# Moving the seven-product heads by two, and exponentials and reciprocals of the other heads to an earlier place

**Profile.** How to read it: one execution, slowest core, us unless ns; L and a number is a source line. 1 busy time by engine, 2 the same in 40 slices (tenths; PEclk the granted TensorE clock), 3 DMA queues, 4 the chain that set the end, 5 groups by cost and what they waited for, 6 DMA issues and landing times.

```text
span 835.2 us, 13347 instructions
## 1 busy us (share of the span) xinstructions
PE 820.1 (98%) x4310; PEld 693.1 (83%) x4310; DVE 533.3 (64%) x1301; ACT 453.8 (54%) x1098; POOL 444.1 (53%) x321
## 2 busy tenths in 40 slices
PE   9999999999999999999999999999999999899997
PEld 7788888888888888888888888888888888787876
DVE  5976486934443494747574576776767776656674
ACT  4745364646354564646453666767676764545332
POOL 0187436361625455352712566777767776544365
PEclk9999999999999999999999999999999999999999
DMA  6365769866363628687679897878878788432011
GB/s 251 132 226 200 275 228 351 297 240 219 135 217 133 222 81 279 224 304 282 247 290 292 283 362 243 290 252 289 277 264 286 247 284 281 151 124 64 1 38 64
DMA packets 105827, 186.35 MB, mean 223 GB/s; under 512 B 8480, under 2 KB 50592, under 8 KB 105760
## 3 DMA queue, kind: packets, MB, share of 16 engines
q1 hardware_dynamic: 105760, 185.52, 63.7%
HBM read 114.71 MB, written 70.78 MB: 222 GB/s over the span
## 4 chain that ended last, share of the span: by engine, by line
PE 87%; DVE 6%; ACT 3%; POOL 3%; issue 2%; POOLq 0%; ACTq 0%; DVEq 0%
PE chain L1686 10%; PE chain L1688 10%; PE chain L1687 10%; PE extra L1686 8%; PE extra L1688 7%; PE extra L1687 7%; PE chain L1870 6%; PE chain L1835 5%; PE extra L1914 4%; PE extra L1920 4%; PE extra L1917 4%; PE extra L1847 3%; ACT probs L989 2%; PE extra L1884 2%; PE extra L1890 1%
## 5 line engine op out<-in xcount | busy, mean ns | idle before, releaser
L710 POOL TENSOR_TENSOR w_lo<-w_raw,w_hi 128x1024 fp32r<-128x1024 f32 x33 | 81.9, 2481 | 195.9 <-ACT w_hi L854 195.9
L989 ACT ACTIVATE probs<-probs,neg_max 128x128 f32<-128x128 f32 x256 | 99.4, 391 | 39.1 <-DVE neg_max L1402 38.9
L746 POOL TENSOR_TENSOR probs<-probs,prob_scale 128x512 f32<-128x512 f32 x64 | 66.6, 1040 | 84.5 <-DVE prob_scale L1413 83.1
L854 ACT ACTIVATE w_hi<-w_raw 128x1024 fp32r<-128x1024 f32 x59 | 62.4, 1059 | 70.6 <-PE extra L1688 59.2
L1686 PE MATMUL chain<-t_hi,w_hi 128*128 128x512 f32 x256 | 100.0, 391 | 0.0
L1688 PE MATMUL chain<-t_hi,w_lo 128*128 128x512 f32 x256 | 99.6, 389 | 0.0
L1687 PE MATMUL chain<-t_lo,w_hi 128*128 128x512 f32 x256 | 99.6, 389 | 0.0
L738 POOL TENSOR_TENSOR full_bias<-mask_bias,pos_bias 128x1024 f32<-128x1024 f32 x32 | 76.6, 2393 | 40.8 <-DVE neg_max L1402 20.6
L1686 PE MATMUL extra<-t_hi,w_hi 128*128 128x512 f32 x192 | 74.9, 390 | 0.0
L1687 PE MATMUL extra<-t_lo,w_hi 128*128 128x512 f32 x192 | 74.7, 389 | 0.0
L1688 PE MATMUL extra<-t_hi,w_lo 128*128 128x512 f32 x192 | 74.7, 389 | 0.0
(11 more groups left out here) (219 smaller groups left out, 2067.9 us busy)
## 6 DMA issues: line engine op xcount, KB each, us to landing
w_ring<-wo_scr SPq DMA_DIRECT2D x35, 512.0 KB, 5.8
kT<-k_scr SPq DMA_DIRECT2D x32, 512.0 KB, 4.0
qT<-q_scr SPq DMA_DIRECT2D x32, 512.0 KB, 5.5
v<-v_scr SPq DMA_DIRECT2D x32, 512.0 KB, 4.6
v_scr<-dve_out SPq DMA_DIRECT2D x48, 256.0 KB, 4.2
k_scr<-dve_out SPq DMA_DIRECT2D x48, 256.0 KB, 2.5
q_scr<-dve_out SPq DMA_DIRECT2D x48, 256.0 KB, 4.0
wo_scr<-t_sum SPq DMA_DIRECT2D x20, 512.0 KB, 3.4
```

The costliest lines, as they stand in the source:

```text
L710: pool.tensor_tensor(w_lo[i][:, :], w_from[i][:, :], w_hi[i][:, :].bitcast(F32), ALU.subtract).then_inc(w_lo_made[i], 1)
L989: ins = act.activation(probs[p][:, b, :], probs[p][:, b, :], ACT.Exp, bias=neg_max[:, p, b:b + 1], scale=-1.0, accum_out=sums[:, p, b:b + 1])
```

**Timings so far.**

- median of 3 runs: 836.87 us (836.77 to 836.97)
- the profiled execution: 836.98 us, its span 835.2 us
- PE / PE weight loads busy: 820.1 us (98%) / 693.1 us (83%)
- DVE / ACT / POOL busy: 533.3 us (64%) / 453.8 us (54%) / 444.1 us (53%)
- chain that ended last: PE 87%, DVE 6%, ACT 3%, POOL 3%, issue 2%
- one exponential, `probs` L989, ACT: mean 391 ns, 256 of them
- granted clock: 0.999 of full speed

**Computes.**

```python
def xattn(hidden, ctx, mask, position_bias, ln_weight, w_q, w_k, w_v, w_out):
    x = rmsnorm(hidden, ln_weight)
    h_q, h_k, h_v = (x @ w_q.T), (ctx @ w_k.T), (ctx @ w_v.T)      # each as 32 heads of 128
    score = einsum('bqhd,bkhd->bhqk', h_q, h_k) + position_bias[None]
    score = where(mask, score, -inf)
    score = where(mask, softmax(score, -1), 0.0)
    attn = einsum('bhqk,bkhd->bqhd', score, h_v).reshape(b, lq, H * DH)
    return hidden + attn @ w_out.T

x = x + tanh(g_xattn) * xattn(layernorm(x), ctx, ...)
x = x + tanh(g_ffn) * ffn(layernorm(x))     # a base product plus a top-2 routed low-rank product
```

**Patch.** Three standard turns of two heads now precede the turns by seven (heads 6 to 25 instead of 4 to 23), and three follow, instead of two and four. In standard heads ScalarE makes the exponentials of the second half of head h+2 between the two copies of transposed probabilities, not at the end of the head; VectorE makes the reciprocals that need them at the end of head h, ahead of the adds of the `behind` items, not at the start of head h+1. GpSimd makes the low half of the seventh sum before that of the fourth. The ring's first weights wait for the last standard turn before the turns by seven that used the ring, which is now turn 2, made during turn 3 (heads 6 to 9). The weights of the feed-forward part are split in heads 28, 29, 29, 30, 30 instead of 26 to 30.

```diff
-TURNS = (2, 2, 4, 4, 4, 4, 4, 2, 2, 2, 2)
-BY_SEVEN = range(2, 7)
+TURNS = (2, 2, 2, 4, 4, 4, 4, 4, 2, 2, 2)
+BY_SEVEN = range(3, 8)
 PAIRS = 2
-FIRST_BY_SEVEN = 4
+FIRST_BY_SEVEN = 6
...
+REST_STEPS = (S_P5, S_P6, S_P7, S_P4)
...
+def of_rest(count, i):
+    return len(REST_STEPS) * count + REST_STEPS.index(i) + 1
...
+def in_forms(n):
+    return n % 2 == 0 if n < BY_SEVEN[0] else (n - BY_SEVEN[-1]) % 2 == 0
+
+def last_in_forms(which):
+    return max(n for n in range(BY_SEVEN[0]) if in_forms(n) == which)
...
-    freed_at = {k: done_with(0) if k < 4 else done_with(1) if k in WO_PLACES else 0 for k in range(FORM_PLACES)}
+    freed_at = {k: done_with(last_in_forms(True)) if k < 4 else done_with(last_in_forms(False)) if k in WO_PLACES else 0
+                for k in range(FORM_PLACES)}
...
-            pieces_at[LAST - 1 - C + i] += [("last", i)]
+            pieces_at[LAST - (3, 2, 2, 1, 1)[i]] += [("last", i)]
...
 # load_form, SyncE: the first load of each place of w_ring
                 else:
-                    sp.wait_ge(out_projected, done_with(0))
+                    sp.wait_ge(out_projected, done_with(last_in_forms(True)))
...
 # GpSimd
                 if second:
-                    for i in (S_P4, S_P7):
+                    for i in REST_STEPS[2:]:
                         sum_lo(h - 1, i)
...
 # ScalarE, head h
                 first_half_rounded(h)
+                ahead = 0 < h and h + 2 < H
                 if h + 1 < H:
                     copy_probsT(h + 1, 0)
+                if ahead and not by_seven(h):
+                    exp_scores(h + 2, 1)
+                if h + 1 < H:
                     copy_probsT(h + 1, 1)
                 second_half_rounded(h)
-                if 0 < h and h + 2 < H:
+                if ahead and by_seven(h):
                     exp_scores(h + 2, 1)
...
 # VectorE, head h
-                if 1 < h and h + 1 < H:
+
+                early = 1 if before and before[0][0] == "unit" else 0
+                if summed and h + 1 < H:
                     prob_scales(h + 1, 1)
-
-                early = 1 if before and before[0][0] == "unit" else 0
                 for item in before[:early]:
                     add_out(item)
...
                 first_half_rest(h)
                 if ahead:
                     negate_and_max(h + 2, 1)
+                    if not by_seven(h):
+                        prob_scales(h + 2, 1)
                 for item in behind:
                     add_out(item)
```

More of the change, by code:

```diff
@@ L350, in piece_place @@
                 j = i - FIRST_OF[TURN_OF[i]]
-                if TURN_OF[i] % 2 == 0:
+                if in_forms(TURN_OF[i]):
                     return w_ring[j][:, 0, :].bitcast(F32R), w_ring[j][:, 1, :].bitcast(F32R)
@@ L360, in attn_place @@
             j = h - FIRST_OF[TURN_OF[h]]
-            both = forms if TURN_OF[h] % 2 == 0 else attn_std
+            both = forms if in_forms(TURN_OF[h]) else attn_std
             return both[:, 2 * j, :], both[:, 2 * j + 1, :]
@@ L1016, in attn_rounded @@
                 if TURN_OF[h] == BY_SEVEN[-1] + 1:
-                    act.wait_ge(out_projected, done_with(1))
+                    act.wait_ge(out_projected, done_with(last_in_forms(False)))
                 elif TURN_OF[h] > 1:
@@ L1034, in keep_b12 @@
                 if count > 0:
-                    act.wait_ge(sum_lo_made, of_sum(count - 1, S_P7))
+                    act.wait_ge(sum_lo_made, of_rest(count - 1, S_P7))
                 act.activation(kept_b12[:, :], attended[1][:, :], ACT.Copy).then_inc(blocks_read, 1)
@@ L1433, in sum_p5 @@
                 if count > 0:
-                    dve.wait_ge(sum_lo_made, of_sum(count - 1, S_P4))
+                    dve.wait_ge(sum_lo_made, of_rest(count - 1, S_P4))
                 dve.tensor_tensor(kept_s1[:, :], attended[0][:, :], kept_b12[:, :], ALU.subtract).then_inc(
@@ L1443, in sum_p6 @@
                 if count > 0:
-                    dve.wait_ge(sum_lo_made, of_sum(count - 1, S_P6))
+                    dve.wait_ge(sum_lo_made, of_rest(count - 1, S_P6))
                 dve.scalar_tensor_tensor(out=kept_s2[:, :], in0=attended[1][:, :], scalar=-1.0, in1=kept_s1[:, :],
@@ L1451, in sum_p4 @@
                 dve.wait_ge(sums_made, of_sum(count, S_P6))
-                dve.wait_ge(sum_lo_made, of_sum(count, S_P5))
+                dve.wait_ge(sum_lo_made, of_rest(count, S_P5))
                 dve.scalar_tensor_tensor(out=kept_s1[:, :], in0=kept_s2[:, :], scalar=-1.0, in1=attended[0][:, :],
@@ L1906, in put_unit @@
                 else:
-                    pe.wait_ge(sum_lo_made, of_sum(last_pair, i))
+                    pe.wait_ge(sum_lo_made, of_rest(last_pair, i))
                 todo = list(turn) if turn else []
```

**Effect.** Run time went up by 1.1%.

The changed kernel takes 845.92 us (median of 6 runs, 843.29 to 848.24) against 836.82 us before (836.46 to 837.27): ratio 1.0108, 95% interval 1.0089 to 1.0127. It is slower by 9.1 us, and its runs lie 5 us apart where those of before lie within 0.8 us. They are ordered by the mean granted clock of TensorE: 843.29 us at 1.000, 844.69 and 845.92 at 0.997, 845.93 and 846.99 at 0.995, 848.24 at 0.994. So part of the loss goes with a lower clock, and part is there at full clock: 843.29 is still 6.5 us above before.

What follows compares the result with a forecast made beforehand. The prediction took TensorE to bound the head loop. Its terms, -4.8 + 3.9 + 2.6 + 4.0 = +5.7 us, gave 842.6 us, range 838.8 to 846.0, with slower at 0.82.

Steps and rivals of the forecast that it cites:

- adds behind would wait for exponentials, and TensorE for its bank: Heads 26 to 29: adds stand behind late exponentials; 1.3 us lost in each of 26 and 27, 2.5 in 28, 1.5 in 29.
- head 10 would wait for the ring's first weights: Start of head 10: first weights load only after turn 2's last tile; 5.8 us load against 1.9 us work, +3.9 us once.
- all 4.8 us of the old waits: Late standard heads: four TensorE waits for its bank, behind late reciprocals and tile adds, all taken as gone, -4.8 us.
- one of its two reasons: For the 4.8 us gain in late standard heads: earlier reciprocals, and the first two of these heads no longer carrying backs.
- waits alone make the sum: Whole kernel: the forecast change was summed only from TensorE waits removed and added, -4.8 + 3.9 + 2.6 + 4.0 = +5.7 us.
- The case for the other side: TensorE's queue slack covers the waits behind and the load lands early: 4.8 us go, about 3 return, 835.0 us; faster 0.10.

**Why the prediction was right, and what it left out.**

The main cause of the 9.1 us is one place in VectorE's list: the reciprocals of head h+2 were put ahead of the adds that free the output banks of head h. With the adds put ahead again and all else of the change kept, the kernel took 834.12 us, 11.8 us less than the changed kernel and 0.3% less than the one before.

The forecast was 842.6 us, 838.8 to 846.0. The median of 845.92 us lies 0.1 us below the upper bound and two of the six runs lie above it, so that the range held is luck; the direction and the places of the waits are not.

- That adds behind would wait for exponentials, and TensorE for its bank: right, and nearly in size. About 1.3 us had been forecast in each of heads 26 and 27 and 4.0 us in heads 28 and 29 together; the trace has 2.0 and 0.9, 2.5 and 1.8 us, 7.2 in place of 6.6. Of the 2.0 us in head 26, 1.1 us are a scale that took 1.22 us in place of its usual 0.16; about 0.5 us had been put down for it and the reciprocal. The wait is read off as a race: copy of the probabilities, four exponentials of 0.39 us, reciprocal, add, against two more items of TensorE. With the new order alone in the old turns the kernel took 846.47 us, so this does not hang on the move.
- That head 10 would wait for the ring's first weights: right in mechanism, mis-sized. Forecast 3.9 us from the median landing time of 5.8 us, measured 2.0 us: the load that mattered landed in 4.0 us, and in 3.2 us with the old order, where the wait was 1.2 us. With that wait taken away the median was 1.8 us lower, though the runs overlap.
- That all 4.8 us of the old waits, for the add of a tile whose way was blocked by late reciprocals, would go: nearly right for the whole change, about 1 us stayed, but one of its two reasons wins nothing. The first two late heads were said to be relieved because they no longer carry backs; they are, but the backs move to later heads and the waits with them. With the old order in the moved turns the waits for adds came to 6.4 us, and the kernel took 839.20 us, 2.7 us more than before. With the new order alone in the old turns 2.0 us of them stayed, so it is mainly that order which takes them away.
- That waits alone make the sum: this is the step that failed. The forecast sum was +5.7 us (842.6 us); the waits of the profiled run came to +5.3, the one run at full granted clock shows +6.5 (843.29 us), and the median is +9.1. That +5.3 lies so near +5.7 is in part luck: 1.9 us less at the ring and 0.9 us less at VectorE's sums, which the forecast left out, stand against 0.6 us more behind the exponentials and 1.8 us of short waits for adds that were taken as gone or not foreseen. The rest is TensorE at the lower of its two clock levels behind the longest waits, 3.4 us in the profiled run: after waits of 1.97 and 2.55 us the granted clock was 0.68 and 0.66 over the next 5 us, and products of 0.40 us took 0.63. The Trainium skill, page "TensorE: Matmul & The Clock Gate", section "HAM oscillation — how this bites in real kernels", describes a TensorE that is throttled after waits inside a kernel, waits for DMA longer than any here. The trace agrees that it is throttled after waits, but here 1.97 and 2.55 us, for an add, were enough.
- The case for the other side, that the waits behind would be covered and the time fall to 835.0 us, needed the adds to come in time. With the adds put first they do, and there the time did fall, to 834.12 us.

**What to carry to other kernels.**

When an operation is moved earlier in an engine's list, look at what now stands behind it and who waits for that: here reciprocals that nobody needed for most of a head were put ahead of adds that TensorE needed within two items. Two banks cover an add only if the adding engine is free to do it; the Trainium skill, page "Perfetto Trace Analysis", section "Matmuls", asks for a rotation of banks so that the clearing of one overlaps the products of the next, and the 1.97 us wait here shows that rotation without the right order in the clearing engine's list does not give that. Price a wait of TensorE as more than its length if it is as long as the longest here, because the clock can fall behind it.

**What the runs showed of the hardware.**

The lower clock came behind single waits in an otherwise busy stretch, and not behind each of them: in the profiled run of the changed kernel behind 1.97 and 2.55 us in heads 26 and 28, but not behind 1.97 us at the ring or 1.82 us in head 29, and in the kernel before behind none of the four of up to 1.45 us. With the new order alone in the old turns it came behind one of two waits of 2.5 us and not behind the other. The length of the wait alone does not decide it, and what does stays open. The time varies from run to run with it: 843.29 us at a mean clock of 1.000, 848.24 at 0.994. With the adds first, with no wait in the head loop above 1.2 us, seven runs lie within 1.0 us, all at 1.000.
